# LayerNorm statistics taken tile by tile behind the step that finishes each tile

**Profile.** One profiled execution on the slowest core, in us unless ns is written; L12 is line 12 of the kernel. 1 busy time (PEld: TensorE's weight loads), 2 busy tenths in 40 slices (PEclk: granted clock), 3 DMA queues, 4 the chain that ended last, 5 costly groups with the idle time before them and its releaser, 6 DMA issues. The chain is left out here.

```text
span 3008.8 us, 43268 instructions
## 1 busy us (share of the span) xinstructions
PE 2408.8 (80%) x16030; PEld 1410.1 (47%) x16030; DVE 1944.5 (65%) x4585; ACT 1443.0 (48%) x3177; POOL 734.8 (24%) x1088
## 2 busy tenths in 40 slices
PE   4897879868789777688778877877988689879767
PEld 2444435434445433344345444544555356546545
DVE  2654576577465787565766568656756676667667
ACT  2455434434433343334545566645755566657411
POOL 0010012100012002120023332333543344446322
PEclk8998889989899897898999989987999889889889
DMA  6244321112402103311121121222121211220000
GB/s 174 61 111 93 91 77 38 29 44 44 134 18 48 45 2 72 89 32 25 45 58 29 39 54 30 46 57 40 31 49 29 66 25 44 57 52 8 26 29 15
DMA packets 95376, 154.74 MB, mean 51 GB/s; under 512 B 12062, under 2 KB 79782, under 8 KB 88542
## 3 DMA queue, kind: packets, MB, share of 16 engines
q1 hardware_dynamic: 87358, 120.85, 17.9%
q0 software_dynamic: 7808, 31.13, 3.4%
HBM read 102.92 MB, written 49.02 MB: 50 GB/s over the span
## 5 line engine op out<-in xcount | busy, mean ns | idle before, releaser
L1724 ACT ACTIVATE prob<-bank 128x512 f32<-128x512 f32 (+3 forms) x768 | 346.5, 495 | 391.5 <-PE bank L841 199.2
L1277 DVE TENSOR_REDUCE row_max<-bank 128x1 f32<-128x512 f32 (+3 forms) x768 | 385.5, 550 | 203.0 <-PE bank L824 177.9
L1763 ACT ACTIVATE prob<-prob 128x512 f32<-128x512 f32 (+3 forms) x768 | 368.0, 523 | 118.0 <-DVE prob L1328 116.3
L821 PE MATMUL bank<-SK,SQ 102*128 102x512 bf16 (+3 forms) x768 | 246.0, 359 | 97.7 <-DMA SK<-const_ones_rows 40.2
L1969 POOL TENSOR_TENSOR prob<-prob,Y 128x128 f32<-128x128 f32 x512 | 239.2, 489 | 272.1 <-ACT prob L1763 270.7
L841 PE MATMUL bank<-SQ,SK 105*128 105x512 bf16 (+3 forms) x768 | 247.9, 355 | 54.3 <-DVE row_max L1277 19.1
L1027 PE MATMUL bank<-arena 128*128 128x385 f32 (+2 forms) x640 | 256.2, 528 | 33.8 <-DMA arena<-VO_dram 21.0
L909 PE MATMUL bank<-SQ,SK 96*128 96x512 bf16 (+3 forms) x768 | 209.6, 349 | 88.0 <-DVE prob L1328 65.8
L1055 PE MATMUL bank<-arena 128*128 128x256 f32 (+1 forms) x960 | 261.5, 401 | 3.1 <-DVE arena L1422 1.4
L1328 DVE TENSOR_SCALAR prob<-bank 128x512 int32<-128x512 int32 (+3 forms) x384 | 202.5, 548 | 67.2 <-PE bank L909 65.7
L1658 ACT ACTIVATE arena<-bank 128x256 f32<-128x256 f32 (+5 forms) x260 | 131.8, 510 | 194.9 <-PE bank L758 65.9
(11 more groups left out here) (207 smaller groups left out, 4519.2 us busy)
## 6 DMA issues: line engine op xcount, KB each, us to landing
qk_dram<-qk_parts SPq DMA_DIRECT2D x128, 192.0 KB, 2.8
SQ<-qk_dram SPq DMA_DIRECT2D x32, 384.0 KB
SK<-qk_dram SPq DMA_DIRECT2D x32, 384.0 KB
SQ<-qk_dram SPq DMA_DIRECT2D x32, 256.0 KB
SK<-qk_dram SPq DMA_DIRECT2D x32, 256.0 KB
A_dram<-arena SPq DMA_DIRECT2D x48, 154.0 KB
VO_dram<-arena SPq DMA_DIRECT2D x48, 154.0 KB
arena<-fp_gu_dram POOLq DMA_DIRECT2D x4, 1408.0 KB, 6.5
```

What stands on the lines that cost most here:

```text
L821: mm = e.matmul(bank[:, 0:width], SQ[s][0:MAX_ROW, h, t * P:(t + 1) * P], SK[s][0:MAX_ROW, h, k0:k0 + width], start=True, stop=True)
L1277: e.reduce_max(row_max[:, h, t, half:half + 1], bank[:, 0:max_width(t, half)], AX.X).then_inc(vector_emptied, 1)
L1724: e.activation(prob[number % NPROB][:, 0:width], bank[:, 0:width], ACT.Exp).then_inc(scalar_emptied, 1)
L1763: e.activation(pr, pr, ACT.Square, bias=EPS_POW / 2, scale=0.5).then_inc(squared, 1)
```

**Starting point.**

| | before |
|---|---|
| median of 3 runs, us | 3006.21 (2999.2 to 3007.65) |
| profiled execution, us | 3010.13 |
| span of the profile, us | 3008.8 |
| TensorE (PE) busy, us | 2408.8 (80%) |
| VectorE (DVE) busy, us | 1944.5 (65%) |
| ScalarE (ACT) busy, us | 1443.0 (48%) |
| GpSimd (POOL) busy, us | 734.8 (24%) |
| TensorE clock granted, mean | 0.898 |

**Reference program.**

```python
    x = x + _L0_attn_ref(_layernorm(x, axis=-1), L0_attn_w_attn, L0_attn_w_proj)
    x = x + _L0_xattn_ref(_layernorm(x, axis=-1), ctx_768, ...)
    x = x + _L0_ffn_ref(_layernorm(x, axis=-1), ...)
    x = x + _L1_attn_ref(_layernorm(x, axis=-1), L1_attn_W)
    x = x + _L1_xattn_ref(_layernorm(x, axis=-1), ctx_768, ...)
    x = x + _L1_ffn_ref(_layernorm(x, axis=-1), ...)
```

**Change tried.** The statistics become steps of their own. `ln_tile` takes bn_stats and bn_aggr of one tile; it stands directly behind the step in which VectorE adds the last contribution to that tile (projection, attention powers, cross attention output, feed-forward output), and for the opening load the eight stand in a row, spread over the old cost. `ln_end` computes the reciprocal square root of all eight tiles, now with three Newton steps instead of four, and counts up a semaphore of its own, on which the normalisation waits. Normalising stays where it was. The old bursts are gone. The buffers for mean, variance and result are now divided by use instead of by stream. The diff leaves out removed functions and the tables that name the steps.

```diff
--- before.py
+++ after.py
@@ -106,7 +106,10 @@
 
 
 def front_steps(l, b):
-    yield ("stats_a", l, b), LN_COST
+    if l == 0:
+        for t in range(NT):
+            yield ("ln_tile", "a0", b, t), LN_COST // NT
+    yield ("ln_end", f"a{l}", b), 0
     for t in range(0, NT + 2, 2):
         if t < NT:
             yield ("norm_a", l, b, t), 0
@@ -188,12 +191,17 @@
         yield ("out_both", n, half), 800
         yield ("near", n, half), 0
         yield ("far", n, half), 600
+        if n % NG == NG - 1:
+            for t in range(half * TPB, (half + 1) * TPB):
+                yield ("ln_tile", "x1", n // NG % BATCH, t), 100
 
 
 def out_projection_steps(b):
     for t in range(0, NT, 2):
         yield ("yT", b, t), 0
         yield ("proj", b, t), 2000
+        for j in range(2):
+            yield ("ln_tile", "x0", b, t + j), 0
 
 
 def first_layer_steps(b):
@@ -308,6 +316,8 @@
         else:
             for k in range(0, nk, 2):
                 yield ("x_out", l, b, t, k), 430 * min(2, nk - k)
+            yield ("ln_tile", f"f{l}", b, t), 0
+    yield ("ln_end", f"x{l}", b), 0
     yield ("x_begin", l, b), START_COST
     yield from staged(NT, ((0, 0), (1, 1), (2, 2), (5, 3), (3, 2), (6, 3), (4, 2)), pieces)
 
...
@@ -327,6 +337,8 @@
             yield ("b_hT", b, t), 750
         else:
             yield ("b_down", b, t), 1100
+            yield ("ln_tile", "a1", b, t), 0
+    yield ("ln_end", "f0", b), 0
     yield ("b_begin", b), START_COST
     yield from staged(NT, ((0, 0), (2, 2), (3, 2), (4, 3), (1, 1), (5, 3)), pieces)
 
...
@@ -525,8 +538,9 @@
         V_decayed = [sb(f"V_decayed{i}", [P, TPB + i, HG * VD + STRIP - VD]) for i in range(TPB)]
         comb = sb("comb", [P, TPB, HG, D + 1])
         tern_scale = sb("tern_scale", [P, 3])
-        stats_mem = {s: (sb(f"ln_stats_{s}", [P, NT, 6]), sb(f"ln_mv_{s}", [P, NT, 2]), sb(f"ln_y_{s}", [P, NT]),
-                         sb(f"ln_t_{s}", [P, NT]), sb(f"ln_v_{s}", [P, NT])) for s in "ab"}
+        ln_stats, ln_t, ln_v = sb("ln_stats", [P, NT, 6]), sb("ln_t", [P, NT]), sb("ln_v", [P, NT])
+        ln_y = {s: sb(f"ln_y_{s}", [P, NT]) for s in "axf"}
+        ln_mv = {s: sb(f"ln_mv_{s}", [P, n, NT, 2]) for s, n in (("a0", 1), ("a1", BATCH), ("x", 1), ("f", 1))}
         xn_a = [sb(f"xn_a{i}", [P, 2, C]) for i in range(2)]
         xn_b = [sb(f"xn_b{i}", [P, C]) for i in range(2)]
         ARENA = 9600
...
@@ -711,20 +726,32 @@
         def cross_tile(l, b, t):
             return (l * BATCH + b) * NT + t
 
-        def x_ready(engine, l, b, s):
-
-            if s == "a":
-                if l == 0:
-                    engine.wait_ge(x_here[b], 16)
-                else:
-                    engine.wait_ge(*empty("b_down", b, NT - 1))
-            elif s == "cross":
-                if l == 0:
-                    engine.wait_ge(*empty("proj", b, NT - 2))
-                else:
-                    engine.wait_ge(x_powered, 2 * ((b + 1) * NG))
+        def tile_ready(engine, use, b, t):
+
+            if use == "a0":
+                engine.wait_ge(x_here[b], 16)
+            elif use == "a1":
+                engine.wait_ge(*empty("b_down", b, t))
+            elif use == "x0":
+                engine.wait_ge(*empty("proj", b, t // 2 * 2))
+            elif use == "x1":
+                engine.wait_ge(x_powered, 2 * (b * NG + NG - 1) + t // TPB + 1)
             else:
-                engine.wait_ge(*empty("x_out", l, b, NT - 1, 0))
+                engine.wait_ge(*empty("x_out", int(use[1]), b, t, 0))
+
+        def norm_of(use, b):
+
+            s = use[0]
+            return ln_mv[use if s == "a" else s][:, b if use == "a1" else 0], ln_y[s]
+
+        def norm_number(use, b):
+            return nth["ln_end", use, b] + 1
+
+        at = {step: i for i, step in enumerate(order)}
+        for b in range(1, BATCH):
+            assert at["x_norm", 0, b - 1, NT - 1] < at["ln_tile", "x0", b, 0]
+            assert at["x_norm", 1, b - 1, NT - 1] < at["ln_tile", "x1", b, 0]
+        assert at["x_norm", 0, BATCH - 1, NT - 1] < at["ln_tile", "x1", 0, 0]
 
         def xn_b_uses(kind, l, b, t):
 
...
@@ -1160,47 +1187,48 @@
                 e.tensor_copy(mask_qk[:, :], masks_f[:, 0, :])
                 e.tensor_copy(mask_kq[:, :, :], masks_f[:, 1:2, :].to_broadcast([P, TPB, P])).then_inc(masks_made, 1)
 
-            def layer_norm_stats(b, s):
-                stats, mv, y, tmp, v = stats_mem[s]
-                for t in range(NT):
-                    st = e.bn_stats(stats[:, t, :], X[:, b, t, :])
-                note(st)
-                after()
-                for t in range(NT):
-                    ag = e.bn_aggr(mv[:, t, :], stats[:, t, :])
-                note(ag)
-                after()
-                note(e.tensor_scalar(v[:, :], mv[:, :, 1:2].rearrange("p t o -> p (t o)"), EPS_LN, None, ALU.add))
-                yi, vi = y[:, :].bitcast(I32), v[:, :].bitcast(I32)
+            def ln_tile(use, b, t):
+                mv, _ = norm_of(use, b)
+                tile_ready(go, use, b, t)
+                go.wait_ge(dve_own, aggregated[t])
+                note(e.bn_stats(ln_stats[:, t, :], X[:, b, t, :]))
+                after()
+                note(e.bn_aggr(mv[:, t, :], ln_stats[:, t, :]))
+                aggregated[t] = own[0]
+
+            def ln_end(use, b):
+                mv, y = norm_of(use, b)
+                after()
+                note(e.tensor_scalar(ln_v[:, :], mv[:, :, 1:2].rearrange("p t o -> p (t o)"), EPS_LN, None, ALU.add))
+                yi, vi = y[:, :].bitcast(I32), ln_v[:, :].bitcast(I32)
                 after()
                 note(e.tensor_scalar(yi, vi, 1, None, ALU.logical_shift_right))
                 after()
                 note(e.tensor_scalar(yi, yi, -1.0, RSQRT_BITS, ALU.mult, ALU.add))
-                for _ in range(4):
+                for n in range(3):
                     after()
-                    note(e.tensor_tensor(tmp[:, :], y[:, :], y[:, :], ALU.mult))
+                    note(e.tensor_tensor(ln_t[:, :], y[:, :], y[:, :], ALU.mult))
                     after()
-                    note(e.scalar_tensor_tensor(tmp[:, :], tmp[:, :], -0.5, v[:, :], ALU.mult, ALU.mult))
+                    note(e.scalar_tensor_tensor(ln_t[:, :], ln_t[:, :], -0.5, ln_v[:, :], ALU.mult, ALU.mult))
                     after()
-                    note(e.scalar_tensor_tensor(y[:, :], tmp[:, :], 1.5, y[:, :], ALU.add, ALU.mult))
-                stats_end[s] = own[0]
-
-            def normed(dst, b, s, t):
-                _, mv, y, _, _ = stats_mem[s]
-                go.wait_ge(dve_own, stats_end[s])
+                    last = e.scalar_tensor_tensor(y[:, :], ln_t[:, :], 1.5, y[:, :], ALU.add, ALU.mult)
+                    if n < 2:
+                        note(last)
+                last.then_inc(norms_known, 1)
+
+            def normed(dst, use, b, t):
+
+                mv, y = norm_of(use, b)
+                go.wait_ge(norms_known, norm_number(use, b))
                 return e.tensor_scalar(dst, X[:, b, t, :], mv[:, t, 0:1], y[:, t:t + 1], ALU.subtract, ALU.mult)
-
-            def stats_a(l, b):
-                x_ready(go, l, b, "a")
-                layer_norm_stats(b, "a")
 
             def norm_a_(l, b, t):
                 number = nth["norm_a", l, b, t]
                 if number >= 2:
                     lb, lt = divmod(number - 2, NT // 2)
                     go.wait_ge(*full("xnT", lb // BATCH, lb % BATCH, 2 * lt))
-                normed(xn_a[t // 2 % 2][:, 0, :], b, "a", t)
-                normed(xn_a[t // 2 % 2][:, 1, :], b, "a", t + 1).then_inc(xn_a_made, 1)
+                normed(xn_a[t // 2 % 2][:, 0, :], f"a{l}", b, t)
+                normed(xn_a[t // 2 % 2][:, 1, :], f"a{l}", b, t + 1).then_inc(xn_a_made, 1)
 
             def cut(l, b, q):
                 number = nth["qk", l, b, q]
...
@@ -1385,10 +1413,6 @@
                 go.wait_ge(tern_stored, 16 * n)
                 e.tensor_scalar(tern_bf, tern_tmp, -1.0, None, ALU.max).then_inc(tern_made, 1)
 
-            def x_begin(l, b):
-                x_ready(go, l, b, "cross")
-                layer_norm_stats(b, "b")
-
             def xn_b_free(number):
 
                 if number < 2:
...
```

More of the change, by code:

```diff
@@ L358, in pieces @@
                 yield ("f_down", b, t, k), 430 * min(2, nk - k)
+    yield ("ln_end", "f1", b), 0
     yield ("f_begin", b), START_COST
@@ L588, in build @@
         xn_a_made, xn_b_made = sem("xn_a_made"), sem("xn_b_made")
+        norms_known = sem("norms_known")
         qk_hi_made, qk_cut = sem("qk_hi_made"), sem("qk_cut")
@@ L1146, in vector_program @@
             go = Waits(e)
-            own, stats_end, part_done = [0], {}, {}
+            own, aggregated, part_done = [0], [0] * NT, {}
             def after():
@@ L1407, in x_norm @@
                 xn_b_free(number)
-                normed(xn_b[number % 2][:, :], b, "b", t).then_inc(xn_b_made, 1)
```

(19 more changed lines are left out.)

**Estimate beforehand.** TensorE was taken to bound most of the run (80% busy), except during layer-norm bursts. The sum was 3006 - 60 (bursts) + 10 (longer pairs) = 2956 us, 8 times in 10 within 2918 to 2996 us.

**After the run.** Slower: a run takes 1.4% more time than it did.

The changed kernel takes 3045.73 us in the median of four runs (3044.7 to 3048.23), the kernel before 3002.99 us on the same chip: a ratio of 1.0143, 95% interval 1.0124 to 1.0162. It is 43 us slower; 2956 us were forecast, 2918 to 2996 us the range.

The account below looks back on a forecast made before the run.

Parts of the forecast that it names:

- The step that failed in the sum: Statistics pairs behind their tiles: 24 us more VectorE time, mostly in idle time at 65% busy, charged at 10 us.
- mostly in idle time: VectorE, 65% busy: the pairs' 24 us of added time was to fall mostly in its idle time; 10 us charged.
- The gain at the burst: 24 layer-norm bursts: 3.6 us less per burst, some 2.5 us of it back for TensorE, 60 us in all.
- a burst costs TensorE time: Layer-norm burst windows: TensorE lost about 2.5 and 4 us in the two looked at.
- the rival, that a burst hides behind the weight loads that start beside it: Layer-norm bursts: hidden behind weight loads, so nothing is gained; part of the 3030 us case; 0.08 for slower by over 0.3%.
- strongest counter-case: Pairs before evictions and maxima TensorE awaits, bursts hidden behind loads: no gain, 24 us on the path, 3030 us; slower 0.08.
- Its 24 us: VectorE: 38 us more for pairs over batching, less 14 us for the dropped iteration, falling on the path.
- The last feed-forward's shorter burst: Last feed-forward burst: gives nothing, as GpSimd issues two weight loads until 2906.34, after VectorE is done.
- Pairs do take longer than batched statistics: VectorE statistics: a pair about 0.62 us with its two waits, batched about 0.42; 192 x 0.2 = 38 us more.

**Why the prediction was wrong.**

It forecast 2956 us, 50 us faster; the change was 43 us slower (3045.73 against 3002.99 us). Two things made this. One was priced wrongly in the sum, the other was not in the sum at all, and neither is larger than the other. Time as a share of the kernel before:

| | order of the other steps as before | order as changed |
|---|---|---|
| statistics in bursts | 1 | 1.0041 |
| statistics behind their tiles | 1.0044 | 1.0143 |

Each of the two costs 12 or 13 us alone and some 30 us on top of the other.

**The step that failed in the sum: work moved behind the tiles was counted as nearly free.** The sum gave the change 2.5 us back for each of 24 bursts, 60 us, and charged 10 us, because only the excess of pairs over batched statistics (24 us) was charged and that was to fall "mostly in idle time", VectorE being busy for 65%. With the order of all other steps held, the moved pairs made the kernel 13 us slower (1.0044) where this sum gave 50 us faster. The extra length of the pairs is not the reason: gathered in a row at the old place, the same instructions cost nothing (0.9998 of the time before). It is their new place. VectorE's idle time is not free time: it waits for TensorE in loops in which TensorE then waits for it. In the lone last cross attention a tile step went from 6.55 to 7.21 us, 0.66 us for a pair that takes 0.56 us, although VectorE stood idle for 1.17 us in it both before and after; TensorE's wait in the same step grew from 1.36 to 2.01 us. In the traces this cross attention grew by 8.6 us with the order held, most of the 13 us. With every pair done twice behind its tile, 131 us more of VectorE's work by start-to-start times made the kernel 123 us slower, 94%.

**A term that was missing: the change edits the schedule.** The static list that all engines walk is merged from two streams by estimated costs. The change moved the statistics of the second layer's first LayerNorm elsewhere and took their figure of 4000 out of the front of that layer's projections. With the other figures it changed, that shifted 2348 of 6074 other steps. With only this figure put back, and the statistics left behind their tiles, the kernel took 3022.71 us, 1.0043 of the time before instead of 1.0143: 30 of the 43 us. In the kernel before, with its bursts untouched, the shifted order alone cost 0.41%, 12 us. About that much is seen in one stretch of the trace, 342.9 us before and 354.4 and 354.5 us in the two kernels with the shifted order. The prediction read the diff for instructions and waits and did not read that it edits the numbers by which the schedule is made, so this term stood at nothing.

**Part of both prices is TensorE's clock, which the prediction did not price.** In the lone last cross attention, tile steps at a mean granted clock of 0.81 took 8.9 us and those at 1.00 took 7.2 us, and before all but the last ran at 1.00. In the stretch of the shifted order about 6 of the 11.5 us are longer busy time of TensorE at 0.86 or 0.87 against 0.91. With every pair doubled behind its tile TensorE's busy time rose by 46 us for the same matmuls, its clock falling from 0.902 to 0.887.

**The gain at the burst was real and was given back.** With the order held, TensorE's busy time in 24 windows of 6.6 us around the LayerNorms went from 53.1 to 107.6 us. A burst was indeed dear: pairs doubled in a row at the burst's place, about 134 us of work, cost 101 us, 75%. So the step "a burst costs TensorE time" held, and the rival, that a burst hides behind the weight loads that start beside it, fell: it wanted under 60 us. What failed is the balance: work at 75% of its length was exchanged for work at 94%. The Trainium skill, page Perfetto Trace Analysis, section Optimizing Scalar/DVE Operations, says: "If Scalar/Vector aren't saturated, but are causing bubbles on other engines, breaking up instructions may allow work to be completed sooner." Here a row of instructions was broken up, the bubbles did close, and the time did not fall: the measurement decides. The pieces landed in loops in which TensorE waits.

**The other side was named, but in part for the wrong reason.** The prediction's strongest counter-case was 3030 us: pairs in front of the operations that TensorE waits for, and bursts hidden behind loads. The first half is what the runs show; the second is not. Its 24 us were the extra length of pairs over batched statistics, which cost nothing at the old place; that the moved pairs then cost 13 us, a number of the same order, is luck. There is no term in it for the order.

**What was right.** The last feed-forward's shorter burst brought nothing: the first normalisation comes 3.7 us behind the last addition instead of 6.9 us, and VectorE then waits 5.14 us for GpSimd. Pairs do take longer than batched statistics, as forecast, though by 0.11 us each and not by 0.2 us (0.53 against 0.42 us from start to start).

**What stays open.** The moved pairs alone cost 13 us and the order alone 12 us, which makes 25, and 43 were measured. Why the two together cost some 17 us more than their sum, give or take 9 by the intervals, was not settled. How the changed kernel's loss divides between waiting and a lower clock can't be read, as 60 matmul records are missing from its trace. What lowers the clock in some of the tail's steps and not in others was not tested. Only part of the order's loss was traced to a place, and no run changed only the gate steps there.

**What to carry to other kernels.**

In a list that is merged by cost figures, a figure is part of the schedule: when a piece of work is moved, first move it with the order of everything else held, and run each of the two changes without the other, as each can cost more on top of the other than alone. An engine that is busy for two thirds may still have no free time; ask whether its idle gaps are waits inside a loop that waits for it in turn, and double the work in question to read its price, here 94% in one place and 75% in the other, TensorE's waiting and its slower work together. Breaking up a burst that makes a hole elsewhere did not pay here, because the pieces landed in such loops.

**What was not expected of the hardware.**

Waits between dependent operations of VectorE cost time. In the burst, eight bn_stats without waits between them took 2.70 us, 0.34 us each, though one alone lasts 0.41 us, and eight bn_aggr 0.64 us; as pairs with a semaphore wait between the two, eight took 4.2 us in a row, the bn_aggr starting about 0.43 us behind its bn_stats. With every pair doubled in a row, the next bn_stats starts 0.21 us behind a bn_aggr that it waits for and 0.10 us behind one that it does not wait for. The Trainium skill, page VectorE: DVE Perf Modes, section The DRAIN you can't avoid, says of chained copies that "the semaphore costs nothing extra here"; for these operations the trace does not agree.

Executions of the very same instructions drift apart. Up to the last projection of batch 2 (counted from 0) the change, the run with the order of before and the run with one figure put back hold identical lists, and yet that addition started 15.4, 4.3 and 14.3 us later than in the kernel before. Three traces of the same list thus lie 11 us apart there, and a difference of that size between two single traces, early in the run, says nothing; the conclusions above rest on the timed runs and on differences inside one stretch.
